# Filter loads of four groups during the edge stage, and early moments over 128 channels in six groups

### What is the reference?

```python
gray = einsum('bchw,c->bhw', x, GRAY)                      # edge stage
h = sum(abs(conv3x3(gray, scharr))) / 2                    # two filters
u = layernorm(layernorm(h)) * gamma + beta                 # tokens: 256 rows of each image
K = real(C @ exp(Lambda * pos))                            # 64 complex modes, one long filter per channel
h = h + causal_conv(u, K) + D * u                          # along the rows
a = layernorm(h)
h = h + bitlinear(silu(bitlinear(a, w_gate)) * bitlinear(a, w_up), w_down)   # 256 -> 1024 -> 256
```

### What does the change do?

The chain from the filters' taps to `kpair` is put earlier: the transpose for the largest tap, the spread of the maximum and the scaling each move by one or two edge units, and the powers' transpose and `state_weights` move behind them. The queue now loads one weight matrix, writes the filters, loads four groups, then the two other weight matrices, then the rest. The slots that groups 0 to 3 use are permuted, so that the first two lie where no scratch data is; the halves to be cleared move with them. `head_stats` now runs behind groups 7 to 12 instead of 9 to 13, and since CA = 16 * (first group + 1), it covers 128 channels instead of 160.

```diff
-    CLEAR_AT = {6: 0, 8: 1, 10: 5}
+    CLEAR_AT = {6: 2, 8: 3, 10: 5}
...
-    HEADS_AT = {9: (0, 4), 10: (4, 7), 11: (7, 11), 12: (11, 14), 13: (14, 16)}
+    HEADS_AT = {7: (0, 3), 8: (3, 6), 9: (6, 8), 10: (8, 11), 11: (11, 13), 12: (13, 16)}
     CA = CG * (min(HEADS_AT) + 1)
     CB = H - CA
...
-        slot32 = [toe[:, i * BLOCKS:(i + 1) * BLOCKS] for i in range(TS - 1)] + [gray_b[:, :]]
+        slot32 = [toe[:, i * BLOCKS:(i + 1) * BLOCKS] for i in (2, 3, 1, 0, 4)] + [gray_b[:, :]]
...
-            for i in range(3):
-                load_weights(i)
+            load_weights(0)
             sp.wait_ge(s_kpair, 1)
             sp.dma_start(filters.rearrange("p l c e -> p (l c e)"), kpair.rearrange("p l c e -> p (l c e)")).then_inc(s_kd, 16)
             sp.wait_ge(s_kd, 16)
+            for i in range(2):
+                load_toeplitz(i)
             sp.wait_ge(s_seamd, 16)
-            for i in range(TS):
+            load_toeplitz(2)
+            sp.wait_ge(s_powT, 1)
+            load_toeplitz(3)
+            for i in range(1, 3):
+                load_weights(i)
+            for i in range(4, TS):
                 load_toeplitz(i)
...
-            clear(2)
-            clear(3)
+            clear(0)
+            clear(1)
...
                     pool.wait_ge(s_glo, NU)
+                    pool.wait_ge(s_powT, 1)
                     clear(CLEAR_AT[i])
...
             def powers_transposed():
                 pe.wait_ge(s_pow, 1)
-                pe.wait_ge(s_kmax, 1)
+                pe.wait_ge(s_kpair, 1)
...
             def largest_tap():
-                pe.wait_ge(s_sw, 1)
+                pe.wait_ge(s_kmax, 1)
...
                 if k == 10:
+                    largest_tap()
+                if k == 11:
+                    largest_spread()
+                if k == 13:
                     powers_transposed()
-                if k == 11:
-                    largest_tap()
-                if k == 13:
-                    largest_spread()
...
                 if k == 11:
+                    filter_largest()
+                if k == 12:
+                    filter_parts()
+                if k == 14:
                     state_weights()
-                if k == 12:
-                    filter_largest()
                 for g, half in STATS_AT.get(k, ()):
                     token_stats(g, half)
-                if k == 14:
-                    filter_parts()
```

### What does the profiler show before the change?

How to read it: one execution, slowest core, us unless ns; L and a number is a source line. 1 busy time by engine, 2 the same in 40 slices (tenths; PEclk the granted TensorE clock), 3 DMA queues, 4 the chain that set the end, 5 groups by cost and what they waited for, 6 DMA issues and landing times. The chain is left out here.

```text
span 266.2 us, 5484 instructions
## 1 busy us (share of the span) xinstructions
PE 228.4 (86%) x1862; PEld 135.8 (51%) x1862; DVE 222.3 (83%) x379; ACT 181.7 (68%) x310; POOL 194.8 (73%) x302
## 2 busy tenths in 40 slices
PE   0499999999983899799999659598888999999975
PEld 0144544544431666487787423255555665566654
DVE  3888787997979929376589998999998899999993
ACT  5454446469999686349991349949785896877733
POOL 8547789589999799999940066867898566976682
PEclk9999999999998999799999967999999999999999
DMA  6899977480769999999999000333439755557564
GB/s 197 258 317 281 289 229 241 129 270 2 260 181 221 219 219 219 219 191 221 174 234 146 0 2 0 62 67 72 99 83 156 166 131 118 118 131 167 133 155 165
DMA packets 78122, 43.55 MB, mean 164 GB/s; under 512 B 42509, under 2 KB 77709, under 8 KB 78095
## 3 DMA queue, kind: packets, MB, share of 16 engines
q1 hardware_dynamic: 78088, 43.22, 71.5%
q10 hardware_dynamic: 10, 0.03, 0.0%
HBM read 29.31 MB, written 4.49 MB: 127 GB/s over the span
## 5 line engine op out<-in xcount | busy, mean ns | idle before, releaser
L1158 PE MATMUL psum<-mixed,bparts 128*128 128x512 f16 x288 | 66.1, 390 | 10.2 <-POOL mixed L685 10.2
L1158 PEld LDWEIGHTS psum<-mixed,bparts 128*128 128x128 f16 x288 | 28.4, 99 | 45.6 <-POOL mixed L685 10.2
L836 POOL TENSOR_SCALAR toe<-toe,ptm 128x1024 f16<-128x1024 f32 x31 | 34.8, 1123 | 8.5 <-DVE ptm L1791 4.1
L1775 DVE TENSOR_TENSOR toe<-psum,raw 128x1024 f32<-128x1024 f32 x30 | 36.7, 1222 | 3.7 <-ACT raw L1089 2.4
L1089 ACT ACTIVATE raw<-psum,gsc 128x1024 f32<-128x1024 f32 x32 | 35.8, 1117 | 1.8 <-PE psum L1321 1.7
L1779 DVE TENSOR_REDUCE ptm<-toe 128x1 f32<-128x1024 f32 x30 | 36.4, 1214 | 0.6
L1321 PE MATMUL psum<-wgT,mixed 128*128 128x512 bf16 x128 | 34.5, 394 | 2.8 <-ACT raw L1089 2.8
L1321 PE MATMUL psum<-wuT,mixed 128*128 128x512 bf16 x128 | 33.7, 387 | 0.0
L1344 PE MATMUL psum<-wdT,toe 128*128 128x256 f16 x256 | 33.1, 273 | 0.0
L1662 DVE SCALAR_TENSOR_TENSOR h<-psum,ksc,h 128x512 f32<-128x512 f32 (+2 forms) x17 | 18.5, 1091 | 16.7 <-PE psum L1270 11.9
L761 POOL TENSOR_TENSOR h<-h,bias 128x512 f32<-128x512 f32 x16 | 31.7, 2021 | 0.1
(11 more groups left out here) (216 smaller groups left out, 496.8 us busy)
## 6 DMA issues: line engine op xcount, KB each, us to landing
img<-in_x_dram SPq DMA_DIRECT2D x16, 768.0 KB, 6.8
toe<-filters SPq DMA_DIRECT2D x14, 512.0 KB, 9.7
out_dram<-h SPq DMA_DIRECT2D x32, 128.0 KB, 2.0
toe<-filters SPq DMA_DIRECT2D x14, 256.0 KB, 10.6
raw<-in_L_ffn_w_gate_dram SPq DMA_DIRECT2D x1, 1024.0 KB, 7.2
img<-in_L_ffn_w_up_dram SPq DMA_DIRECT2D x1, 1024.0 KB, 5.6
img<-in_L_ffn_w_down_dram SPq DMA_DIRECT2D x1, 1024.0 KB, 7.8
gray_b<-filters SPq DMA_DIRECT2D x2, 512.0 KB, 9.5
```

The source lines that it names most:

```text
L836: pool.tensor_scalar(pq[:, n % QR, :], prod[:, n % PR, :], ptm[:, 2, n % TR:n % TR + 1], HMAGIC, op0=ALU.mult, op1=ALU.add).then_inc(s_pq, 1)
L1158: last = T.matmul(dst, bparts[:, bp, 3 * o + dx, :], gparts[:, u % PS, gp, :, dx:dx + H], start=(dx + i == 0), stop=(dx + i == 4))
L1775: V.tensor_tensor(prod[:, n % PR].rearrange("p (j n) -> p j n", j=2), psum[:, 2 + 2 * (n % 2):4 + 2 * (n % 2), :], gate[:, n % 2].rearrang ...
```

### How fast was the old version?

| what | before |
|---|---|
| time, median of 3 (us) | 266.42 (265.32 to 267.27) |
| time of the profiled execution (us) | 267.99 |
| its span (us) | 266.2 |
| TensorE matmul busy | 228.4 us (86%) |
| VectorE busy | 222.3 us (83%) |
| GpSimd busy | 194.8 us (73%) |
| ScalarE busy | 181.7 us (68%) |
| near matmuls | 88.3 to 148 us |
| granted TensorE clock, mean | 0.974 |

### What did the forecast say?

The prediction took transfers and VectorE's part as possible bounds of the convolution stage (88 to 152 us). It summed 266.4 + 0.5 (tail moments) - 2.2 (early moments) - 0.2 (earlier filters) = 264.5 us, range 261.5 to 267.0.

### What happened to the run time?

The edit cost 1.5% of the run time.

The changed kernel takes 270.19 us (median of 4, 269.3 to 271.15) against 266.27 us for the kernel before (median of 4, 265.32 to 267.27): a ratio of 1.0147, with a 95% interval of 1.0089 to 1.0206. It is slower. The profiled execution of the changed kernel took 271.15 us (span 269.4 us), that of the kernel before 267.99 us (span 266.2 us), so the two traces have 3.2 us of the 3.9 us between the medians.

The account below looks back on a forecast made before the run.

Parts of the forecast that it names:

- the earlier write and the new order of loads: Ahead of the convolution stage: filters written at about 67 us, four groups landing before the first convolution; gain 0 to 0.5 us.
- this stage waits for the layer norm's moments and not for filters: Start of the convolution stage: the first convolution matmul at 88.3 us waits for the moments, so earlier filters gain little.
- The queue's last byte moves by no more than 1 us: Convolution stage's transfers: same bytes, two weight loads moved behind the filters, so the queue's end shifts 1 us at most.
- The early moments give 2.2 us: End of the convolution stage: six moments move to groups 7 and 8, cutting VectorE's backlog 2.5 us, about 2.2 gained.
- The reading of the moments: VectorE behind the last convolution groups: moments take 0.42 us each, and none is left behind groups 13 and 14.
- The longer tail moments cost 0.5 us: Tail moments: 64 more elements add about 0.07 us to each one's 0.31 us, 0.5 us in all.
- The prediction's way to the other side: Convolution stage: early filter traffic and group 8's moments delay TensorE as much as they save; 267.5 us, no separate chance given.

### Why was the prediction wrong?

It forecast 264.5 us; 270.2 us were measured.

**The main cause is a late start of the convolution stage, 6.0 us (first state matmul at 89.96 instead of 83.95 us), and it comes from the tap scaling and the early filter loads together.** The prediction counted the earlier write and the new order of loads as a gain of 0 to 0.5 us (0.2 us in its sum), because this stage waits for the layer norm's moments and not for filters. That is right for the start, but it took the moments themselves for untouched, and this is the step that failed: in place of 0.2 us gained, the start came 6.0 us later. The moments' own chain runs over VectorE, ScalarE and the queue in just the stretch where the change put new work.

- About 3.0 us are the scaling's. VectorE's scaling of the filter taps was moved ahead of its work for the last gray unit and took 4.2 us there instead of 2.2. ScalarE, which scales the tokens in one unbroken chain up to the last moments, idled 3.18 us for that unit. With the filter loads held back until the row copy had landed, exactly this part stayed: ScalarE wrote the seam row of the last unit at 82.94 instead of 79.91 us, VectorE waited 2.12 us for it, and the start was at 86.95 us. With the scaling one unit later and the weights loaded first, ScalarE idled 2.47 us and the start was at 86.64 us.
- About 3.0 us are the row copy's. This is a transfer of at most 8 KB of a seam row into `h`, issued by ScalarE, which the moments of the last edge units need. It lands 6.9 us after its issue beside the early loads, and VectorE waits 5.28 us for it; with the loads held back it landed in 1.5 us, and the start came 3.0 us earlier.

TensorE's clock has little part in it: behind the first state matmul the engine runs at 1.2 GHz for 3.4 us in the kernel before and 4.0 us in the changed one.

**The queue's last byte moves by no more than 1 us.** This missed too: the stage's last transfer ends at about 148 us instead of 145, in part perhaps because the late start frees the slots later. The filters were ready at 69.2 us, not about 67, and with the weights behind them the queue's bulk loads began at 71.2 instead of 66.9 us, so 4.3 us of transfer time were left idle but for the filters' 256 KB. In the changed kernel this is hidden by the late start: no filter matmul shows a wait for its load. It comes up as soon as the start is mended: with the loads held for the row copy the last groups waited 3.8 us for filters and the kernel took 272.3 us; with the scaling one unit later they waited 2.5 us and it took 269.2 us. In the kernel before, with nothing moved but 2 MB of weights 4.2 us later, the loads began 4.5 us later, the last groups waited 3.1 us, and the time was 269.4 us against 265.7. So the kernel before had about 1.4 us to spare in its transfers (an estimate, 4.5 less 3.1), and the change moved both limits of the stage the wrong way. No run took the late start away alone and brought the time back: each that shortened it met the transfers, or, with the weights first, kept 2.7 us of it and took 269.7 us.

**The early moments give 2.2 us.** The mechanism was right (no transpose waited for an add any more) and its size was off. Put into the kernel before alone they gave nothing, a ratio of 1.0013 (0.9969 to 1.0056), as its trace has other waits of TensorE behind VectorE's backlog. Within the changed kernel, with and without them, they shortened the convolution stage by 1.0 us. The reading of the moments was loose as well: group 14 had none to lose, and behind group 11 the four took 3.03 us in the kernel before, 0.76 us each and not 0.42.

**The longer tail moments cost 0.5 us.** Right in kind: 0.07 us for each, as forecast, and 0.7 us longer in the last stage with them than without.

The sum of the trace: 6.0 us late, 1.0 us back from the moments, about 2.5 us back because a TensorE stall of 2.46 us (ahead of 108.38 us) is missing in the changed kernel's trace, 0.7 us more in the last stage: 3.2 us, the difference of the spans. The stall, in the kernel before:

```profile
108.38 1.01 PE L1266 MATMUL psum<-mixed,far_basis 128*128 128x256 f32 x2 [2.46 <-issue]
```

Why it is missing is open. It stands at one and the same matmul, the far part of group 3 with 592 matmuls ahead of it, in all four kernels that have it. These four load the weights ahead of the filters; in the four others the same matmul shows no such wait, but no run shows what it waits for. Nor is its price just its length: TensorE runs at 1.2 GHz behind it (granted clock 0.59 from 108 to 112 us), and the changed kernel has a stretch like that elsewhere (0.60 from 100 to 104 us).

Three of the kernels (loads held, scaling later, moments alone) had last stages of 110.5 to 110.7 us in their traces, 1 us longer than the moments explain. Their traces show what goes with it: these three alone have 3.4 us at 1.2 GHz in the middle of the last stage, from 202 us on, or from 206 us with the loads held, behind a wait of TensorE of 2.07 us for a DMA transfer. The kernel before has the same wait (2.06 us) and keeps its clock, so why the clock fell in the three is open.

The prediction's way to the other side named early filter traffic, but on TensorE and with 267.5 us; the traffic hit an 8 KB copy instead.

### What carries over to other kernels?

Before work is moved forward into a stretch, ask which chain sets the end of that stretch, and on which engine it runs there: idle time of VectorE says nothing if another engine waits for what it does next. Small transfers that a chain waits for have to be issued ahead of bulk loads, or the bulk has to start behind them; here the second way cured the wait for the copy and cost more at the queue's end (272.3 us). And when transfers limit a stage, count the queue's idle time, not the time at which the first load starts: bytes that are ready fill the gap, bytes that depend on a result don't.

### What did the runs show of the hardware?

- The same three VectorE instructions took 0.35, 0.46 and 0.73 us beside little work of GpSimd, and 0.89, 1.26 and 1.45 us beside its `tensor_tensor` chain; one that started 0.15 us ahead of GpSimd's kept its 0.35 us. The Trainium skill, page "SBUF — State Buffer", section "Who interferes with whom", says that VectorE's fast modes of cast and `tensor_scalar`, and its instructions with two inputs in SBUF, share a port pair with GpSimd, and that whoever issues first has it for the whole instruction. The traces agree.
- A copy of at most 8 KB, issued on ScalarE's queue, took 1.5 us with the queue idle, 3.9 us behind 2 MB of weights on SyncE's queue, and 6.9 us beside the filter loads when these had begun 4.3 us ahead of it, but 3.8 us when they had begun 1.4 us ahead. The Trainium skill, page "DMA: Bandwidth & Descriptors", section "Issuing engines are not separate DMA queues", says that transfers of all issuing engines interleave on the same 16 DMA engines. The traces agree that another issuing engine is no way around the traffic; whether the kind of traffic or its amount ahead of the copy makes the difference was not taken apart.
